# Activation remainders of the expert layers on GpSimd instead of VectorE, with the first row store moved

**Profiler page.** One profiled execution on the slowest core, in us unless ns is written; L12 is line 12 of the kernel. 1 busy time (PEld: TensorE's weight loads), 2 busy tenths in 40 slices (PEclk: granted clock), 3 DMA queues, 4 the chain that ended last, 5 costly groups with the idle time before them and its releaser, 6 DMA issues.

```text
span 937.2 us, 18798 instructions
## 1 busy us (share of the span) xinstructions
PE 914.1 (98%) x5746; PEld 861.3 (92%) x5746; DVE 716.1 (76%) x1369; ACT 496.1 (53%) x690; POOL 277.3 (30%) x316
## 2 busy tenths in 40 slices
PE   9999999999999989999999999999999999999985
PEld 6989988889989878999999999999999999999981
DVE  5667877888778876977777777777777777777756
ACT  5345444454444366556666666666666666666521
POOL 4224444435454557743211111111111111110003
PEclk9999999999999998999999999999999999999995
DMA  7423232223322354447866789973663653752009
GB/s 237 158 100 126 98 128 90 90 98 126 102 99 68 96 148 115 109 124 208 217 206 161 200 239 249 255 224 108 153 198 108 158 192 108 179 172 78 17 17 358
DMA packets 91925, 138.68 MB, mean 148 GB/s; under 512 B 28528, under 2 KB 56944, under 8 KB 88688
## 3 DMA queue, kind: packets, MB, share of 16 engines
q1 hardware_dynamic: 84464, 120.86, 43.1%
q0 software_dynamic: 7424, 17.38, 7.0%
HBM read 106.66 MB, written 31.53 MB: 147 GB/s over the span
## 4 chain that ended last, share of the span: by engine, by line
PE 88%; DVE 4%; DMA 2%; issue 2%; POOL 2%; ACT 1%; SPq 0%; DVEq 0%; POOLq 0%; ACTq 0%
PE bank L1321 27%; PE bank L1322 27%; PE bank L1323 27%; DVE x_all L1311 2%; PE bank L1335 1%; PE bank L1404 1%; DMA xg<-xn_dram,idx 1%; DMA idx<-slot_pair 1%; PE bank L1445 1%; DMA wq_raw<-in_wq_t 1%; POOL slot_pair L634 1%; PE bank L1447 0%; POOL xg L664 0%; DVE probs L1018 0%; PE bank L1576 0%
## 5 line engine op out<-in xcount | busy, mean ns | idle before, releaser
L1321 PE MATMUL bank<-h_hi,w_hi 128*128 128x352 f32 x744 | 241.4, 324 | 1.1 <-issue 1.1
L1323 PE MATMUL bank<-h_hi,w_lo 128*128 128x352 f32 x744 | 240.1, 323 | 0.0
L1322 PE MATMUL bank<-h_lo,w_hi 128*128 128x352 f32 x744 | 239.1, 321 | 0.0
L664 POOL DMA_INDIRECT xg<-xn_dram,idx x72 | 89.6, 1244 | 361.6 <-DMA idx<-slot_pair 346.4
L933 DVE TENSOR_TENSOR w_lo<-w_raw,w_hi 128x2048 fp32r<-128x2048 f32 x72 | 166.4, 2310 | 23.3 <-ACT w_hi L821 18.8
L832 ACT ACTIVATE h<-bank,bias 128x352 f32<-128x352 f32 x192 | 95.8, 551 | 141.5 <-PE bank L1323 139.8
L821 ACT ACTIVATE w_hi<-w_raw 128x2048 fp32r<-128x2048 f32 x72 | 137.4, 1909 | 36.4 <-PE bank L1323 33.0
L1321 PEld LDWEIGHTS bank<-h_hi,w_hi 128*128 128x128 f32 x744 | 139.8, 188 | 1.5 <-issue 1.4
L933 DVE TENSOR_TENSOR h_lo<-h,h_hi 128x704 fp32r<-128x704 f32 x86 | 76.3, 888 | 83.6 <-ACT h_hi L838 83.5
L1322 PEld LDWEIGHTS bank<-h_lo,w_hi 128*128 128x128 f32 x744 | 139.7, 188 | 0.0
L1323 PEld LDWEIGHTS bank<-h_hi,w_lo 128*128 128x128 f32 x744 | 139.3, 187 | 0.0
(11 more groups left out here) (215 smaller groups left out, 1735.6 us busy)
## 6 DMA issues: line engine op xcount, KB each, us to landing
w_raw<-in_w SPq DMA_DIRECT2D x24, 1024.0 KB, 5.2
xq<-rows_dram SPq DMA_DIRECT2D x80, 176.0 KB
w_raw<-in_w SPq DMA_DIRECT2D x48, 256.0 KB, 6.7
rows_dram<-xg SPq DMA_DIRECT2D x20, 512.0 KB, 3.3
wb<-slot_pair SPq DMA_DIRECT2D x24, 352.0 KB, 4.0
xt_raw<-in_x_t SPq DMA_DIRECT2D x16, 512.0 KB, 4.0
c_raw<-in_ctx_t SPq DMA_DIRECT2D x16, 512.0 KB, 3.4
x_all<-in_x SPq DMA_DIRECT2D x16, 512.0 KB, 4.5
```

The lines of the kernel that those rows point to most:

```text
L664: pool.indirect_dma_start(xg[0:n, c], None, rows, bass.IndirectOffsetOnAxis(ap=idx[0:n, c, 0:1], axis=0)).then_inc(gathered, 16)
L1321: pe.matmul(out_ap, lh, rh, start=(i == 0), stop=False)
L1322: pe.matmul(out_ap, lh, rl, start=False, stop=False)
L1323: last = pe.matmul(out_ap, ll, rh, start=False, stop=(i == n - 1))
```

**Timings so far.**

| | before |
|---|---|
| profiled execution | 939.05 us |
| its span | 937.2 us |
| TensorE busy | 914.1 us (98%) |
| VectorE busy | 716.1 us (76%) |
| ScalarE busy | 496.1 us (53%) |
| GpSimd busy | 277.3 us (30%) |
| `h_lo` on VectorE, 128x704 | 86 times, 76.3 us in all |
| chain that ended last | TensorE 88%, VectorE 4%, DMA 2%, issue 2%, GpSimd 2% |

**Task.**

```python
x = x + tanh(g_xattn) * xattn(layernorm(x), ctx, Wq, Wkv)      # one head, softmax(q k^T / sqrt(D)) v
# _ffn(layernorm(x)):
logits = einsum('bsd,de->bse', x, gate_w) + gate_b
probs = softmax(logits, axis=1)
vals, idx = top_k(probs, 2)
h = relu(einsum('bsd,edo->ebso', x, w1) + b1)
h = relu(einsum('ebso,eop->ebsp', h, w2) + b2)
y = relu(einsum('ebso,eop->ebsp', h, w3) + b3)
v = einsum('ebso,bse->eo', y, w_tok)       # w_tok: vals of the chosen experts
out = einsum('bse,eo->bso', ind, v)        # ind: 1 for a chosen expert
x = x + tanh(g_ffn) * out
```

**Modification.** In the loop over the tiles the two remainders of each tile (layer 2 of tile j, layer 1 of tile j + 1; two halves each) are made by GpSimd, ahead of its gather for tile j + 3, with the function `h_low` that it already has. The store and the load back of the rows of tile 4 (`BY_BLOCKS`) are moved from the middle of SyncE's tile 1 to just before its loop.

```diff
@@ SyncE
-                by_blocks = not isinstance(j, int) or j + 3 >= BY_BLOCKS
-                if has_tile(3, left) and by_blocks:
+                if has_tile(3, left) and not isinstance(j, int):
                     store_rows(j + 3)
                 if has_tile(4, left):
                     load_idx(j + 4)
                 if has_tile(3, left):
-                    if by_blocks:
+                    if not isinstance(j, int):
                         load_quarters(j + 3)
                     load_w(0, j + 3)
...
             for n in range(NSEND):
                 sp.wait_ge(pair_sent[n], 16 * RC * TOPK * sends_by_end(n))
+            store_rows(BY_BLOCKS)
+            load_quarters(BY_BLOCKS)
             tile_pipeline(sp, tile, tiles)
@@ GpSimd
             def tile(j, left):
+                if has_tile(0, left):
+                    h_low(1, j)
+                if has_tile(1, left):
+                    h_low(0, j + 1)
                 if has_tile(3, left):
                     gather(j + 3)
@@ VectorE
-            def h_rest(n, m):
-                for k in range(2):
-                    dve.wait_ge(h_his[n], 2 * m + k + 1)
-                    low(h_lo[n][:, 2 * k:2 * k + 2], h[:, 2 * k:2 * k + 2], h_hi[n][:, 2 * k:2 * k + 2], h_los[n])
...
             def tile(j, left):
                 if has_tile(0, left):
                     w_low(2, j)
-                    h_rest(1, j)
                 if has_tile(1, left):
                     w_low(1, j + 1)
-                    h_rest(0, j + 1)
```

**After the run.** Change in run time: +0.59%.

The changed kernel takes 943.53 us (median of 11 runs, 939.08 to 947.8) against 938.69 us for the kernel before (11 runs, 936.65 to 939.46): a ratio of 1.0059, with a 95% interval of 1.0037 to 1.0083. It is slower by 4.8 us, and its runs lie three times as far apart. The profiled execution took 942.43 us, with a span of 940.3 us.

A forecast was written before the change was run, and what follows sets the result against it. The prediction took TensorE to bound the kernel where the change acts. Its terms, minus 0 and plus 0 to 1.5 us, led to 939.3 us, range 936 to 943, with a chance of 0.76 of staying within 0.3%.

The forecast's parts named there:

- TensorE bounds the tile loop: From 500 to 700 us TensorE was busy every microsecond, so work taken off VectorE shortens nothing by itself: minus 0.
- the low part was ready 3.6 us after its relu began: Layer 1's last half, made by GpSimd: 3.6 us after the relu's start, 5.3 at worst, leaving 2.4 us or more free.
- The last tile: No layer lies between there; halves follow 3.8 us apart, so 3.6 us just fits; at worst 1.5 us lost, once.
- changes only when transfers start, while TensorE has work: The earlier store, moved out of the way of a weight load, was claimed to add no time.
- The sum: The forecast's total for the whole change: minus 0, plus 0 to 1.5 us.
- feed the tile after the next: Gathers, rows' store and quarter loads come later behind GpSimd's subtractions, but a tile takes 23 us: no cost.
- The way I named for a loss: Gathers waiting on GpSimd for a late store delay the next subtraction; about 1 us in some 21 tiles, 960 us.

**Why the prediction was wrong.**

It forecast no change, 939.3 us in a range of 936 to 943; the kernel takes 943.53 us, against 938.69 before.

**What held.** TensorE bounds the tile loop, so taking 76 us of subtractions off VectorE gains nothing. GpSimd takes 1.72 us for one where VectorE took 0.89, and this is hidden: in the trace the low part was ready 3.6 us after its relu began, as forecast, and TensorE never waited for it in the loop. With the same subtractions on GpSimd, but the gather issued between them and the store in its old place, the kernel took 938.32 us, a ratio of 1.0002 (0.9992 to 1.0013) to the kernel before. The last tile, forecast to just fit, cost one wait of 0.3 us.

**The first step that failed** was that the moved store "changes only when transfers start, while TensorE has work". The sum gave a later start no price. Issued at 420.6 instead of 412.5 us, behind four groups of loads that used to follow it, the store made the quarters (the gathered rows, loaded back for VectorE's transpose) of the loop's first tile late; VectorE stood 9 us for them, and TensorE 1.8 us for the weighted sum that follows in VectorE's program. The move alone, on the kernel before, took 943.28 us, 5.5 us over it: 3.5 us of waiting and then about 3 us at a granted clock of 0.50, which is 1.2 GHz and the lower of two levels. The Trainium skill, "TensorE: Matmul & The Clock Gate", Part 1, tells of a clock gate with two states, which pass half of the pulses or all of them. The trace agrees, with 0.50 and 1.00 in the windows around that wait. In the changed kernel the wait was shorter in its profiled execution, 1.8 us with the clock kept, and putting the store back gained about 2.0 us (4.8 against 2.8 over the kernel before), a difference within the spread of the runs.

**The second** was that late gathers do no harm because they "feed the tile after the next". That is true of TensorE's use of the rows. It left out VectorE and SyncE's queue, which keeps its order: behind the row store, which waits for the gather of tile j + 3, stand the quarters of tile j + 3, the weights of its layer 1 and the broadcast slot weights `wb` of tile j + 1, and VectorE takes the quarters and `wb` in one step of its program, ahead of the weighted sum of tile j + 1. VectorE waited for `wb` 18 times, 48.2 us, where it had waited once for 1.8, and for quarters 7 times, 15.6 us, where it had never waited. The weighted sum has to be out of its PSUM banks when layer 1 of the tile after the next begins, one layer (7.7 us) after layer 3 ends, and that is the deadline which I had not priced. With the store put back and the gather still last on GpSimd the kernel took 940.63 us, 2.8 over its reference; with the gather one step earlier, 938.32, 0.2 over. Holding the gathers of the kernel before back to the same point, with no work moved, took 939.65 us, a ratio of 1.0016 (1.0004 to 1.0028).

**The main cause**, then: two kinds of transfer issued late by SyncE, through VectorE's in-order program, make TensorE stand for the weighted sum, three times and 3.35 us in the profiled execution (3.8 us from matmul to matmul). Each was shown to cost time by itself: the store's move 5.5 us, the gather's place 2.6 us (940.63 less its reference of 937.81, against 938.32 less 938.10). They do not add up, and how the 4.8 us divide between them is not shown. GpSimd's slower arithmetic has 0.2 us, within the noise.

**The way I named for a loss** was near but not it: a gather that holds back the next subtraction, 1 us in each of 21 tiles. In the changed order no gather does that. Put ahead of the subtractions it does: TensorE stood 2.75 us, in the first tile of the loop only, and the kernel took 942.97 us. The upper end of the range, 943 us, lay 3.7 us above the forecast, of which the sum held at most 1.5, and the median is 0.5 us beyond it.

**What stays open.** The stall varies from run to run: the changed kernel ran from 939.08 to 947.8 us. At 947.8 the mean granted clock was 0.980, at 939.08 it was 0.988, which would fit waits now and then followed by half clock, as seen with the store moved alone; but the mean clock alone says little, as the kernel before had 0.982 in an execution of 939.31 us. None of the executions above 943 us was profiled, and the trace of the kernel with the store put back is of its fastest one, without any such wait. From the loop's entry to the end the profiled execution is 5.1 us longer than that of the kernel before, and some 1.2 us of it are in none of the three gaps; two kernels without such a gap differ by 0.7 us there. Why the same late quarters cost TensorE 3.5 us with the subtractions on VectorE and 1.8 us without is not shown either.

**What to carry to other kernels.**

When an operation moves to another engine, follow what stands behind it in that engine's program, and then what stands behind *that* in the queues it feeds: here a gather put behind two subtractions that wait for their layers delayed, through one DMA-issuing queue, a load that had nothing to do with it. A producer running tiles ahead is only as harmless as the other transfers in its queue, so look for the shortest deadline among them. And a wait put ahead in such a queue can close a ring over the tiles. With `wb` and a bias loaded ahead of the row store the kernel took 996 us: an engine that waits for the end of a tile must issue the next tile's loads first.

**What the runs showed of the hardware that was not expected.**

- A wait of TensorE can be followed by half clock, and the length of the wait alone does not tell. With the store moved alone, 3.46 us of waiting were followed by about 3 us at a granted clock of 0.50, with matmuls of 352 columns 0.29 us apart instead of 0.16. With `wb` loaded ahead of the row store, a wait of 2.42 us was followed by 0.50 as well (488 to 491 us). With the gather ahead of both subtractions a wait of 2.75 us kept 1.00, and so did waits of 1.79 and 1.12 us in the changed kernel.
- GpSimd's 128x704 subtraction took 1.72 us at the median and up to 3.83 us. In the loop each of those over 2 us ran beside a `w_lo` subtraction of VectorE, and the one that began second was the longer by nearly the overlap. At 581.12 us, 0.47 us after a `w_lo` of 2.29 us had begun, it took 3.40 us. At 631.27, 0.20 us ahead of a `w_lo`, it took 1.71 us and the `w_lo` 3.66 instead of 2.29. Beside VectorE's transpose, which reads one tile, for 1.65 us of its time, one took 1.80 us (at 469.39). The Trainium skill, "GPSIMD Engine Reference", Specifications, says that GpSimd shares its SBUF interfaces with VectorE and contends with VectorE instructions that have two SBUF inputs. `w_lo` has two, and the trace agrees.
